# One-hots shared between VectorE and ScalarE, indices copied on chip, and dense start-up loads on two queues

### What is the reference?

```python
qi = q[dst]
kj = k[src]
vj = v[src]
alpha = jnp.sum(qi * kj, axis=-1) / jnp.sqrt(jnp.float32(D))
m = jax.ops.segment_max(alpha, dst, num_segments=n)
ex = jnp.exp(alpha - m[dst])
denom = jax.ops.segment_sum(ex, dst, num_segments=n)
a = ex / (denom[dst] + 1e-16)
out = jax.ops.segment_sum(a[..., None] * vj, dst, num_segments=n)
```

### Which lines change?

Three places change. In the edge phase, steps 2 and 4 of every chunk have their plain one-hot made by ScalarE, as Relu(1 - |row - iota|) in two Abs instructions and one Relu, with the weighting of the step between them; TensorE waits for the engine that made the one-hot. The indices of the first five chunks are copied by VectorE, where SyncE loaded all of them by DMA. In the dense phase five small loads are issued from ScalarE's queue, the two weight loads come ahead of the second group's loads on SyncE's queue, and VectorE's first half of group 0's hidden part is placed before its wait for the small loads.

```diff
--- before.py
+++ after.py
@@ -67,6 +67,8 @@
 RING = 5
 KVR = 20
 WR = 4
+BY_ACT = (2, 4)
+BY_DVE = tuple(s for s in range(SPC) if s not in BY_ACT)
 QP = 3
 PITCH = QP * D // 2
 QL = 5
@@ -959,7 +961,7 @@
         RBO = RB0
 
         s_gath = [sem(f"rows_in{r}") for r in range(KVR // 2)]
-        names = ("gather_go", "onehot", "onehotT", "query_rows", "prod", "scored",
+        names = ("gather_go", "onehot", "onehot_act", "distance", "onehotT", "query_rows", "prod", "scored",
                  "marks_set", "marks", "scoreT", "marksT", "fwd_own", "ends", "fwd_rows", "carries", "bwd_own",
                  "upto", "sums", "bwd_rows", "segmax", "shifted", "exped", "maxrow", "exT", "ex",
                  "fixarg", "fixexp", "fixrow", "fixcol", "scale", "rescaled", "weighted", "summed", "added", "link", "turn_go")
@@ -971,8 +973,9 @@
         @block.sync
         def _(sp):
             def load_rows(k):
-                wait(sp, S["scored"], (k.c - RING + 1) * SPC)
-                sp.dma_start(idx[:, k.ring, :], st.src[:, ds(k.c * T, T)]).then_inc(s_idx[k.ring], 16)
+                if not isinstance(k.c, int) or k.c >= RING:
+                    sp.wait_ge(S["scored"], (k.c - RING + 1) * SPC)
+                    sp.dma_start(idx[:, k.ring, :], st.src[:, ds(k.c * T, T)]).then_inc(s_idx[k.ring], 16)
                 for u in range(2):
 
                     wait(sp, S["onehotT"], k.c * SPC - SPC // 2 + u * (SPC // 2))
@@ -1005,6 +1008,8 @@
         @block.vector
         def _(dve):
             cnt = Count(dve, S["link"])
+            for r in range(RING):
+                dve.tensor_copy(idx[:, r, :], st.src[:, r * T:(r + 1) * T]).then_inc(s_idx[r], 16)
             for a in (RF0, RF1, RB0, RB1):
                 cnt.mark(dve.memset(row[:, a, :], NEG))
             dve.memset(score[:, :, :, T:TD], NEG)
@@ -1014,6 +1019,8 @@
 
             def onehot(k, s):
 
+                if s in BY_ACT:
+                    return
                 wait(dve, S["summed"], k.c * SPC + s - OR + 1)
                 dve.tensor_tensor(oh[:, s % OR, :, :], c.iota[0:EP, 0:P].unsqueeze(1).broadcast_to([EP, 2, P]),
                                   st.row[:, ds((k.c * SPC + s) * 2, 2)].unsqueeze(2).broadcast_to([EP, 2, P]),
@@ -1169,6 +1176,19 @@
                 act.wait_ge(S["shifted"], k.c + 1)
                 act.activation(seg[:, :], seg[:, :], ACT.Exp, scale=HD ** -0.5).then_inc(S["exped"], 1)
 
+            def distance(k, s):
+
+                wait(act, S["summed"], k.c * SPC + s - OR + 1)
+                for j in range(2):
+                    m = act.activation(oh[:, s % OR, j, :], c.iota[0:EP, 0:P], ACT.Abs, scale=-1.0,
+                                       bias=st.row[:, ds((k.c * SPC + s) * 2 + j, 1)])
+                m.then_inc(S["distance"], 1)
+
+            def onehot(k, s):
+                act.wait_ge(S["distance"], k.c * len(BY_ACT) + BY_ACT.index(s) + 1)
+                act.activation(oh[:, s % OR, :, :], oh[:, s % OR, :, :], ACT.Relu, scale=-1.0, bias=1.0
+                               ).then_inc(S["onehot_act"], 1)
+
             def softmax_kept(k):
                 act.wait_ge(S["exT"], k.c + 1)
                 act.activation(ex[:, k.ring, :, :].rearrange("p h t -> p (h t)"), exT, ACT.Copy
@@ -1180,8 +1200,12 @@
             def body(k):
                 prv = k.plus(-1)
                 for s in range(SPC):
+                    if prv.step(s) and s in BY_ACT:
+                        distance(*prv.step(s))
                     if prv.step(s):
                         weight(*prv.step(s))
+                    if prv.step(s) and s in BY_ACT:
+                        onehot(*prv.step(s))
                     if s == 5 and k.within(0, NCH):
                         softmax_exp(k)
                     if s == 7 and k.within(0, NCH):
@@ -1212,7 +1236,10 @@
             def sum_step(k, s):
                 q = k.c * SPC + s
                 pe.wait_ge(S["weighted"], q + 1)
-                pe.wait_ge(S["onehot"], q + 1)
+                if s in BY_ACT:
+                    pe.wait_ge(S["onehot_act"], k.c * len(BY_ACT) + BY_ACT.index(s) + 1)
+                else:
+                    pe.wait_ge(S["onehot"], k.c * (SPC - len(BY_ACT)) + BY_DVE.index(s) + 1)
                 wait(pe, S["added"], q - 1)
                 for j in range(2):
                     m = pe.matmul(pa[s % 2][0:P, 0:SLOT], oh[:, s % OR, j, :], wv[:, k.place(s, WR), j, :],
@@ -1273,7 +1300,7 @@
                     if s == 1 and prv.within(1, NCH):
                         pe.wait_ge(S["fixrow"], prv.c)
                         wait(pe, S["scale"], prv.c - 1)
-                        pe.wait_ge(S["onehot"], prv.c * SPC + 1)
+                        pe.wait_ge(S["onehot"], prv.c * len(BY_DVE) + 1)
                         pe.matmul(growT, oh[0:1, 0, 0, :], fix[:, 2, :], start=True, stop=True
                                   ).then_inc(S["fixcol"], 1)
                     if k.within(0, NCH):
@@ -1388,15 +1415,12 @@
                                  src[ds(g.i * (2 * P), 2 * P), :].rearrange("(t p) d -> p t d", p=P)).then_inc(s[g.b], 16)
 
             load(Group(0, 0))
-            for k, name in enumerate(("ln1_g", "ln1_b", "b2", "ln2_g", "ln2_b")):
+            for k, name in ((LG2, "ln2_g"), (LB2, "ln2_b")):
                 sp.dma_start(rows[:, k, :], w["L0_gnn_" + name].partition_broadcast(P)).then_inc(s_c, 16)
             sp.dma_start(rows[:, GAM, :], w["L0_mix_gamma"].partition_broadcast(P)).then_inc(s_c, 16)
-            sp.dma_start(wr[:, :], w["L0_ffn_router_w"]).then_inc(s_c, 16)
-            with nc.allow_non_contiguous_dma("biases by column, a few KB"):
-                sp.dma_start(bf1[:, :], w["L0_gnn_b1"].rearrange("(f p) -> p f", p=128)).then_inc(s_c, 16)
-            load(Group(0, 1))
             sp.dma_start(W1[:, :, :], w["L0_gnn_W1"].rearrange("(c p) n -> p c n", p=128)).then_inc(s_w, 16)
             sp.dma_start(W2[:, :, :], w["L0_gnn_W2"].rearrange("(c p) n -> p c n", p=128)).then_inc(s_w, 16)
+            load(Group(0, 1))
             for e in range(NE):
                 sp.dma_start(xp.We1[:, e, :, :], w["L0_ffn_w1"][e, :, :].rearrange("(c p) n -> p c n", p=128)).then_inc(xp.loaded, 16)
                 sp.dma_start(xp.We2[:, e, :, :], w["L0_ffn_w2"][e, :, :].rearrange("(c p) n -> p c n", p=128)).then_inc(xp.loaded, 16)
@@ -1695,18 +1719,23 @@
                 if prv:
                     route(g.plus(-1))
 
+            hidden_1(Group(0, 0))
             dve.wait_ge(S["wrT_psum"], 1)
             dve.tensor_copy(wrT[:, :, :], pl[:, 0:KC * NE].rearrange("p (c e) -> p c e", c=KC)).then_inc(S["wrT"], 1)
             dve.wait_ge(S["set"], 7)
             dve.tensor_copy(xp.placed[:, :], xp.part[:, :])
             dve.memset(xp.zeros[:, :], 0.0).then_inc(S["zeros"], 1)
             dve.wait_ge(s_c, 16 * NSMALL)
-            hidden_1(Group(0, 0))
             hidden_2(Group(0, 0))
             group_bodies(dve, body, 2, 5)
 
         @block.scalar
         def _(act):
+            for k, name in ((LG1, "ln1_g"), (LB1, "ln1_b"), (FB2, "b2")):
+                act.dma_start(rows[:, k, :], w["L0_gnn_" + name].partition_broadcast(P)).then_inc(s_c, 16)
+            act.dma_start(wr[:, :], w["L0_ffn_router_w"]).then_inc(s_c, 16)
+            with nc.allow_non_contiguous_dma("biases by column, a few KB"):
+                act.dma_start(bf1[:, :], w["L0_gnn_b1"].rearrange("(f p) -> p f", p=128)).then_inc(s_c, 16)
             act.wait_ge(s_c, 16 * NSMALL)
 
             def turned(g, src, dst, psum, made, used, count):
```

### Where does the old version spend its time?

The page is one execution under the profiler, slowest core; times in us unless marked ns, Lnnn a source line. Parts: engine busy times, 40 slices in busy tenths (PEclk is TensorE's granted clock), DMA queues, the critical chain, the costliest instruction groups (busy, mean ns, idle before and its releaser), DMA issues. The chain is left out here.

```text
span 2594.4 us, 54008 instructions
## 1 busy us (share of the span) xinstructions
PE 2049.0 (79%) x10080; PEld 1422.6 (55%) x10081; DVE 1986.4 (77%) x6027; ACT 1334.1 (51%) x4876; POOL 1461.9 (56%) x1664
## 2 busy tenths in 40 slices
PE   7999855788787787877878787659999996588880
PEld 3444433455555555555545555448888885366660
DVE  5777433899999999999999999638888886344446
ACT  2333310577777777777777777714444442122220
POOL 3555203777676676766667677126777777244440
PEclk9999976899999999998899999879999998799995
DMA  4555229887777777777777777252222222233339
GB/s 136 158 156 156 79 60 211 234 230 224 208 223 208 208 225 208 222 207 214 217 209 222 211 222 225 62 169 64 70 70 71 62 79 54 75 98 92 100 85 299
DMA packets 229810, 410.08 MB, mean 158 GB/s; under 512 B 55496, under 2 KB 139948, under 8 KB 229600
## 3 DMA queue, kind: packets, MB, share of 16 engines
q0 software_dynamic: 97024, 259.51, 35.7%
q1 hardware_dynamic: 109402, 121.42, 15.5%
q10 hardware_dynamic: 23174, 27.16, 4.0%
HBM read 336.59 MB, written 70.71 MB: 157 GB/s over the span
## 5 line engine op out<-in xcount | busy, mean ns | idle before, releaser
L998 POOL DMA_INDIRECT e_kv<-kv_rows,e_idx x880 | 837.7, 952 | 378.2 <-issue 193.4
L1149 ACT ACTIVATE e_wv<-e_kv,e_ex 128x65 f32<-128x65 f32 x3520 | 864.0, 337 | 22.5 <-issue 22.5
L1218 PE MATMUL e_pa<-e_wv,e_oh 128*125 128x260 f32 x1760 | 517.0, 419 | 42.2 <-DVE slots L1055 28.2
L1207 PE MATMUL e_pq<-slots,e_ohT 125*128 x2640 | 409.6, 292 | 72.4 <-DVE e_ohT L1026 53.9
L1207 PEld LDWEIGHTS e_pq<-slots,e_ohT 125*128 125x128 bf16 x2640 | 245.2, 102 | 258.6 <-issue 193.4
L1218 PEld LDWEIGHTS e_pa<-e_wv,e_oh 128*125 128x125 f32 x1760 | 315.1, 200 | 118.5 <-ACT e_wv L1149 65.2
L1034 DVE TENSOR_TENSOR e_prod<-e_pq,e_kv 128x512 f32<-128x512 f32 x440 | 297.5, 676 | 24.6 <-DMA e_kv<-kv_rows,e_idx 20.6
L1040 DVE TENSOR_REDUCE e_score<-e_prod 128x8 f32<-128x512 f32 x440 | 298.5, 678 | 4.4 <-issue 3.3
L1915 POOL DMA_INDIRECT expert_rows<-m_y,m_dest x108 | 127.5, 1180 | 188.8 <-DVE m_y L1997 181.9
L1055 DVE SCALAR_TENSOR_TENSOR slots<-slots,e_keep,e_pa 125x260 f32 x440 | 209.4, 476 | 14.2 <-PE e_pa L1218 8.3
L1769 PE MATMUL d_pffn<-d_W,d_fT 128*125 128x256 f32 x800 | 186.6, 382 | 0.0
(11 more groups left out here) (289 smaller groups left out, 3429.6 us busy)
## 6 DMA issues: line engine op xcount, KB each, us to landing
e_rb<-step_rows SPq DMA_DIRECT2D x110, 256.0 KB
e_kv<-kv_rows,e_idx POOLq DMA_INDIRECT x880, 3.8
m_tk<-token_rows SPq DMA_DIRECT2D x108, 126.0 KB
kv_rows<-n_kv SPq DMA_DIRECT2D x50, 225.8 KB
f_ya<-expert_rows SPq DMA_DIRECT2D x25, 448.0 KB
query_parts<-n_qp ACTq DMA_DIRECT2D x50, 168.0 KB
slots<-query_parts ACTq DMA_DIRECT2D x5, 1680.0 KB
n_xt<-in_x_dram SPq DMA_DIRECT2D x25, 250.0 KB
```

What stands on the lines that cost most here:

```text
L998: pool.indirect_dma_start(out=kv[:, r, j, :], out_offset=None, in_=kv_d[:, :], in_offset=bass.IndirectOffsetOnAxis(ap=idx[:, k.ring, 2 * s ...
L1149: m = act.activation(w4[:, j, h, :], kv[:, k.place(s, KVR), j, D + h * VH:D + (h + 1) * VH], ACT.Copy, scale=ex[:, k.ring, h, 2 * s + j:2 ...
L1207: m = pe.matmul(pq[s % 2][0:EP, j * D:(j + 1) * D], ohT[:, s % OR, j, :], c.slots[:, ds(n + 1, 1), part * D // 2:(part + 1) * D // 2] .rea ...
L1218: m = pe.matmul(pa[s % 2][0:P, 0:SLOT], oh[:, s % OR, j, :], wv[:, k.place(s, WR), j, :], start=j == 0, stop=j == 1)
```

### How long did it take before?

| what | value |
|---|---|
| median of 3 runs | 2601.37 us (2599.82 to 2601.8) |
| the profiled execution's own time | 2596.55 us |
| its span in the trace | 2594.4 us |
| TensorE matmuls busy | 2049.0 us (79%) |
| VectorE busy | 1986.4 us (77%) |
| ScalarE busy | 1334.1 us (51%) |
| GpSimd busy | 1461.9 us (56%) |
| first index load to last edge addition | 417.3 to 1675.5 us |

### What happened to the run time?

The edit saved 1.7% of the run time.

The changed kernel took 2554.47 us (median of 4 runs, 2553.37 to 2558.85) beside 2600.6 us for the kernel before (4 runs, 2594.75 to 2601.8). The ratio is 0.9833, with a 95% interval from 0.9819 to 0.9847: 1.5% to 1.8% faster. The profiled execution's own time is 2555.45 us, its span 2553.1 us; by the spans the two profiles are 41.3 us apart.

A forecast was written before the change was run, and what follows sets the result against it. VectorE was taken to set the pace of the steady edge loop. Gains of 38 (edge loop), 7 (index copies) and 6 (dense loads) less 2 us (last chunk) sum to 49 us, giving 2553 us, range 2540 to 2577.

The forecast's parts named there:

- 2.0 us were forecast: Edge loop: two steps of Abs and Relu add 2.0 us a chunk to ScalarE.
- The sum: Whole kernel: 38 for the edge loop, 7 for index copies, 6 for dense loads, less 2 in the last chunk: 49 us.
- The edge loop was put at 38 us: Edge loop: two of eight one-hots leave VectorE, 44.6 us over 55 chunks, less 6 us, so 38 us gained.
- 6 us for three engines close to full: Edge loop: 6 us taken off the gain for three engines over nine tenths busy with short rings between them.
- put at 19.6 us: Edge loop: ScalarE busy 19.6 of 21.9 us a chunk after the change, from about 17.6 us before.
- The 22.7 us that the prediction gave a chunk: Edge loop before the change: a window of 136 us holds six chunks, 22.7 us each.
- the 0.81 us of the sum: Edge loop: VectorE's two one-hots fewer save 0.81 us a chunk, 44.6 us over 55 chunks.
- The index copies were put at 7 us: Start of the edge phase: VectorE's copies end GpSimd's 10.80 us wait for the index DMA, counted as 7 us gained.
- The dense loads were put at 6 us gained: Behind the edge phase: earlier issue shortens TensorE's 14.36 us wait for dense weights, counted as 6 us gained.
- The last chunk's 2 us on ScalarE: Last chunk of the edge phase: ScalarE paces there, so its one-hots cost 2 us.
- The way to the slower side: Edge loop: table loads make ScalarE's chunk 24.7 us, 2.0 us over today's, ending near 2700 us; chance of slower 0.05.

### Why the time came out as predicted, though several terms did not

The prediction was 2553 us, and 2554.47 us was measured. The main cause is the one that was named: VectorE sets the pace of the edge loop, and the change takes two of eight plain one-hots from it. With ScalarE's one-hots alone the kernel took 2555.23 us beside 2596.47 us, ratio 0.9838 (0.9821 to 0.9856), the whole measured gain within the intervals. That ScalarE's added 2.15 us a chunk (2.0 us were forecast) cost nothing in the loop was shown by leaving them out: the mean inner chunk was 20.79 us without them and 20.77 us with them.

The sum held because its errors cancelled:

- The edge loop was put at 38 us, from 44.6 us less 6 us for three engines close to full. The 6 us were not lost: ScalarE was busy for 55.60 of 62.10 us in three inner chunks of the changed kernel, 18.5 us a chunk, and had been put at 19.6 us. The 22.7 us that the prediction gave a chunk is the mean over a window with two turns of the loop; an ordinary chunk took 21.4 us and one at a turn 25.9 us. VectorE's first scan of a chunk's softmax marks the chunks in the trace, 55 scans with 54 intervals. From the first scan to the last the one-hots alone gave 48.0 us: 0.67 us in each of 46 ordinary intervals, less than the 0.81 us of the sum, and 2.15 us in each of the eight with a turn of the loop (where the program jumps back, every fifth chunk), more than it. The sum had no term for the turns. In the changed kernel VectorE's idle time at one turn fell from 4.67 to 3.54 us; why was not isolated.
- The index copies were put at 7 us for an earlier first gather. With the copies alone the kernel took 2583.54 us beside 2596.47 us. The first scan came 9.7 us earlier than in the trace of the kernel before, and 7.7 us earlier than in two other kernels that load the indices by DMA (39.7 us after the phase's start in those, 41.7 us in the kernel before, 32.0 us with the copies), so the start itself was sized about right. The rest of the gain was outside the sum: 4.9 us lay in the loop turns.
- The dense loads were put at 6 us gained. This step was wrong: TensorE's transposes do begin 7 us earlier, but the third group's skip rows, which VectorE needs to go on, stand behind all the expert weights on the same queue, are issued 54.3 us after the phase's start in both kernels and are taken up after 63.3 us in both. The new order alone had a ratio of 1.0002 (0.9992 to 1.0012). The prediction named that queue and still counted 6 us.
- The last chunk's 2 us on ScalarE measured 3.1 us, by the edge phase with and without its one-hots (1204.4 and 1201.3 us).
- The way to the slower side, that Abs and Relu evict the table that Exp needs at 1.28 us a load, was not taken. Neither trace has a table load in the edge phase (both have 1.28 us loads in the dense phase, two to a group). The Trainium skill, "ScalarE: Activation LUTs" under "Table sets: the hidden batching unit", says that cheap functions such as relu, copy and abs are in every set, and the trace agrees.
- No term stood for what the parts do to each other. The gains of the parts alone, 41.2 us for the one-hots, 12.9 us for the copies and none for the loads, make 54 us, and so much did the edge phase gain in the traces; the kernel gained about 46 us (41.3 us by the two profiles). Each of these gains has an interval of 4 to 5 us to either side. In the profiles 10.8 us went in the dense phase, which no line of the diff makes slower by its work. VectorE's waits for its instructions at the three turns of its dense loop grew by 7.2 us (16.45 us in place of 9.24 us), and TensorE then waited 3.63 us for VectorE at the first turn, where it had waited 0.55 us. Behind that wait TensorE ran for 10.2 us at the lower level of its clock (granted 0.50, from 1842.3 us on), and eight matmuls that take 1.89 us at the full level took 3.62 us. The two rows below, the first before and the second after, are the 50 us that begin 220 us after the phase's start, just behind the first turn. They give the window, its length, the busy us of TensorE's matmuls and weight loads, VectorE, ScalarE and GpSimd, the granted clock, the DMA share and GB/s.

```profile
1895.73:1945.73 50.00, 49.03 (x266) 42.53 (x267) 43.50 (x182) 23.68 (x40) 37.45 (x44) 1.00 0.21 64
```

```profile
1840.63:1890.63 50.00, 47.73 (x243) 41.69 (x244) 40.32 (x175) 20.58 (x34) 34.00 (x41) 0.90 0.19 56
```

The granted clock, the third figure from the end, is 1.00 before and 0.90 after. Over the three turns the lower level lasted 20.4 us in the changed kernel. It fell behind turns with short waits too, for 6.8 to 13.6 us in four other kernels, and not at all in the kernel before. Nor does all of the 10.8 us go with the long waits: five kernels with waits of 2.9 to 3.3 us had dense phases of 553.4 to 559.8 us, the kernel before the shortest, and three with long waits had 563.5 to 564.2 us. So 4 to 11 us go with them.

That the long wait goes by the place of the loop in VectorE's stream, and not by the new order of the loads, is shown both ways: with the old order and the loop one instruction earlier the waits stayed (3.24 and 3.14 us at the first turn, dense phase 563.5 us), and with the new order and 86 small memsets that start the loop 86 instructions later they fell to 3.00, 3.14 and 2.94 us. The stretch from the first token rows to the end of the phase was then 485.6 us instead of 494.3 us. In time that kernel measured 2550.14 us (ratio 0.9819, with an interval that overlaps that of the change), so the gain of the padding is shown by its trace alone, and the padding did not clearly bring back the 8 us between 54 and 46: where they went in full stays open. The 4.2 us more in the experts were seen in this one profile and not followed up; in all six other kernels (each part alone, ScalarE's one-hots left out, the old order of the loads, the padding) it took 302.4 to 306.2 us.

### What carries over to other kernels?

Where one engine is over nine tenths busy in a stage and the next engine's wait shows room, moving a fixed operation is worth most of its duration times its count (here 0.67 of 0.81 us in an ordinary chunk). That the engine which takes it over has room can be checked by leaving the moved work out altogether. An earlier start of a phase is worth nothing while a later load of the same queue still lands at the same time: follow the queue to the last load that somebody waits for. A change of one phase moves the code of all phases behind it, so compare the phases that the change does not touch as well before putting a difference down to the change's own work. Compare more than one trace of unchanged code, too: here the first gather of the edge phase went out 8.9, 9.0 and 10.9 us after its start in three kernels that load the same indices in the same way.

### What did the runs show of the hardware?

- A turn of a long loop costs VectorE a wait for its instructions: 2.9 to 3.3 us at each turn of the dense loop (467 recorded instructions a turn) in five kernels, and 4.4 to 6.7 us in the three kernels whose loop starts where the changed kernel's does, or one instruction to either side. The five with short waits start it 6 instructions earlier, or 36 to 86 later. In one trace the long wait is two waits of 3.24 and 3.14 us with a single operation between them, which looks like two fetches one after the other; that is a reading of it, and the sizes and bounds of a fetch were not measured.
- The Trainium skill, "Runtime: NRT & Kernel Launch" under "Instruction fetch mechanics", says that a taken branch to a target outside the part that is loaded forces a fetch before the engine can go on. The waits at the loop turns agree with it; their length and their dependence on the loop's place are what these runs add.
- In the edge loop the granted clock of TensorE was 0.92 in three inner chunks before and 1.00 after, with matmuls busy for 53.09 of 64.40 us and for 50.52 of 62.10 us. VectorE did not wait for TensorE in either stretch (its only waits, 0.6 us in each, are for results of its own), so the clock is no part of the gain there.
- Behind the first turn of the dense loop TensorE waited 3.63 us and its granted clock was then 0.50 for 10.2 us; behind a wait of 0.55 us, in the kernel before, it stayed at 1.00. Eight matmuls took 3.62 us at the lower level and 1.89 us at the full one.
- A load of 8 KB of indices issued at 417.3 us, as the phase began, released the gathers at 428.24 us in the kernel before, 10.9 us later; in two other kernels it took 9.0 and 8.9 us. A copy by VectorE of 0.17 us, begun at 416.38 us, released them at 417.55 us.
